# Transformer block on one core: block-diagonal q and k written by DMA instead of VectorE, loop unrolled, engine orders replaced

## The diff under test

- "blkq" and "blkk" move from VectorE to SyncE: each becomes 16 DMA copies of 8 partitions (one head each) from qT or kT into the diagonal of `qblk` or `kblk`, which are zeroed once at the start. That is 64 DMA issues a pair, with a semaphore for each tile and half.
- All steps are unrolled; the hardware loop and the `sem_inc` marks that belong to it are gone.
- All ORDER tables and BANK are new. The store, the V copies and the block copies have lags 7, 4 and 3 in SyncE's table.

```diff
 PE_ORDER = (
-    (1, "qk", 1), (2, "main", 0, 1), (1, "qk", 2), (2, "nmT", 1), (0, "lnT", "ffn1"), (2, "main", 0, 2), (1, "qk", 3),
-    (2, "main", 1, 0), (2, "pv", 0), (0, "gate", "ffn1", 0), (3, "lnT", "ffn2"), (2, "main", 1, 1), (0, "up", "ffn1", 0),
-    (0, "gate", "ffn1", 1), (2, "main", 1, 2), (3, "gate", "ffn2", 0), (0, "gate", "ffn1", 2), (1, "max", 0, 0),
-    (2, "pv", 1), (0, "up", "ffn1", 1), (3, "gate", "ffn2", 1), (3, "up", "ffn2", 0), (1, "max", 0, 1), (1, "v"),
-    (0, "up", "ffn1", 2), (2, "wo"), (1, "max", 0, 2), (3, "gate", "ffn2", 2), (0, "down", "ffn1"), (3, "up", "ffn2", 1),
-    (3, "up", "ffn2", 2), (1, "max", 1, 0), (2, "lnT", "gelu"), (3, "down", "ffn2"), (1, "max", 1, 1), (2, "w1", 0),
-    (1, "nmT", 0), (2, "w1", 1), (1, "max", 1, 2), (2, "w1", 2), (2, "w1", 3), (1, "main", 0, 0), (0, "lnT", "attn"),
-    (2, "w2"), (0, "qk", 0),
+    (3, "pv", 1), (4, "gate", "ffn2", 0), (4, "gate", "ffn2", 1), (4, "up", "ffn2", 0), (2, "max", 0, 0), (2, "v"),
+    (1, "up", "ffn1", 1), (3, "wo"), (1, "up", "ffn1", 2), (2, "max", 0, 1), (1, "down", "ffn1"), (4, "gate", "ffn2", 2),
+    (4, "up", "ffn2", 1), (2, "max", 0, 2), (4, "up", "ffn2", 2), (3, "lnT", "gelu"), (2, "max", 1, 0), (4, "down", "ffn2"),
+    (2, "max", 1, 1), (3, "w1", 0), (3, "w1", 1), (2, "nmT", 0), (2, "max", 1, 2), (3, "w1", 2), (3, "w1", 3),
+    (1, "lnT", "attn"), (2, "main", 0, 0), (3, "w2"), (1, "qk", 0), (1, "qk", 1), (0, "lnT", "ffn1"), (1, "qk", 2),
+    (2, "main", 0, 1), (1, "qk", 3), (2, "nmT", 1), (2, "main", 0, 2), (0, "gate", "ffn1", 0), (0, "up", "ffn1", 0),
+    (2, "main", 1, 0), (2, "pv", 0), (2, "main", 1, 1), (3, "lnT", "ffn2"), (0, "gate", "ffn1", 1), (2, "main", 1, 2),
+    (0, "gate", "ffn1", 2),
 )
...
 SP_ORDER = (
-    (3, "vdma"), (0, "load"), (4, "store"),
+    (7, "store"), (4, "vdma"), (3, "blkq", 0), (3, "blkk", 0), (3, "blkk", 1), (3, "blkq", 1), (0, "load"),
 )
 BANK = {
...
+        blkq_done = [count(f"blkq_done{s}", 16 * 16) for s in range(2)]
+        blkk_done = [count(f"blkk_done{s}", 16 * 16) for s in range(2)]
         v_full = count("v_full")
         vn_done = count("vn_done")
         vblk_done = count("vblk_done", 16 * 16)
...
-
-        def walk(eng, order, part):
-            def step(k, odd):
+
+        def walk(order, part):
+            for k in range(PAIRS + max(lag for lag, *_ in order)):
                 for lag, name, *which in order:
-                    i = k - lag
-                    if not isinstance(k, int) or 0 <= i < PAIRS:
-                        part(k, i, (odd + lag) % 2, name, *which)
-
-            depth = max(lag for lag, *_ in order)
-            loop_from = depth + 2 + depth % 2
-            for k in range(loop_from):
-                step(k, k % 2)
-            with eng.Fori(loop_from, PAIRS - 1, 2) as k:
-                step(k, 0)
-                step(k + 1, 1)
-            for k in range(PAIRS, PAIRS + depth):
-                step(k, k % 2)
+                    if 0 <= k - lag < PAIRS:
+                        part(k, k - lag, (k - lag) % 2, name, *which)
 
         block = ctx.enter_context(nc.Block())
 
...
-            def part(k, i, par, name):
+            def part(k, i, par, name, w=None):
                 if name == "load":
                     sp.wait_ge(x1_done.sem, x1_done.of(i - 2))
-                    sp.sem_inc(sync_passed.sem, 1)
                     sp.wait_ge(x_loaded.sem, x_loaded.of(i - 1))
-                    sp.sem_inc(sync_passed.sem, 1)
                     sp.dma_start(x_in[par][:], x_view[i]).then_inc(x_loaded.sem, 16)
-                    if is_first(i):
+                    if i == 0:
                         for tile, name in LOADS:
                             sp.dma_start(tile, a[name]).then_inc(loaded.sem, 16)
                 elif name == "vdma":
-                    if is_first(i):
-                        sp.wait_ge(blocks_set.sem, 4)
+                    if i == 0:
+                        sp.wait_ge(blocks_set.sem, 8)
                     sp.wait_ge(pv_done.sem, pv_done.of(i - 2))
-                    sp.sem_inc(sync_passed.sem, 1)
                     sp.wait_ge(vn_done.sem, vn_done.of(i))
                     blocks = vblk[par][:].rearrange("p (t b) j c -> p t b j c", t=NT)
                     for b in range(P // BLK):
                         for j in range(J):
                             sp.dma_start(blocks[BLK * j:BLK * j + BLK, :, b, j],
                                          vn[BLK * b:BLK * b + BLK, :, BLK * j:BLK * j + BLK]).then_inc(vblk_done.sem, 16)
+                elif name in ("blkq", "blkk"):
+                    src, to, done = (qT, qblk, blkq_done) if name == "blkq" else (kT, kblk, blkk_done)
+                    if i == 0:
+                        sp.wait_ge(blocks_set.sem, 8)
+                    if name == "blkq":
+                        sp.wait_ge(max_full.sem, max_full.of(i - 1, 3 * w + 3))
+                        sp.wait_ge(r_done.sem, r_done.of(i, 1))
+                    else:
+                        sp.wait_ge(main_full.sem, main_full.of(i - 1, 3 * w + 3))
+                        sp.wait_ge(r_done.sem, r_done.of(i, 2))
+                    for g in range(G):
+                        for j in range(J):
+                            own = slice(BLK * g + HD * j, BLK * g + HD * j + HD)
+                            sp.dma_start(to[w][own, :, j], src[par][own, w * T:(w + 1) * T].rearrange("p (b t) -> p b t", b=NB))\
+                                .then_inc(done[w].sem, 16)
                 elif name == "store":
                     sp.wait_ge(out_done.sem, out_done.of(i))
-                    sp.sem_inc(sync_passed.sem, 1)
                     sp.wait_ge(out_stored.sem, out_stored.of(i - 1))
-                    sp.sem_inc(sync_passed.sem, 1)
                     sp.dma_start(out_view[i], x2[par][:]).then_inc(out_stored.sem, 16)
 
-            walk(sp, SP_ORDER, part)
+            walk(SP_ORDER, part)
             sp.wait_ge(out_stored.sem, 16 * PAIRS)
 
...
                 pool.memset(nparts[n][:], 0.0).then_inc(blocks_set.sem, 1)
-            pool.wait_ge(blocks_set.sem, 4)
+                pool.memset(qblk[n][:], 0.0).then_inc(blocks_set.sem, 1)
+                pool.memset(kblk[n][:], 0.0).then_inc(blocks_set.sem, 1)
+            pool.wait_ge(blocks_set.sem, 8)
 
             def part(k, i, par, name, w=None):
                 if name == "rs":
...
                 elif name == "max":
-                    pe.wait_ge(blkq_done.sem, blkq_done.of(i, w + 1))
+                    pe.wait_ge(blkq_done[w].sem, blkq_done[w].of(i))
                     pe.wait_ge(r_done.sem, r_done.of(i, 2))
                     blocks = MAX_UNITS[c]
...
                                      (cosT, sinT)[w % 2].unsqueeze(1).to_broadcast([P, 2, T]), ALU.mult).then_inc(rot_done.sem, 1)
-                elif name in ("blkq", "blkk"):
-                    src, to, done = (qT, qblk, blkq_done) if name == "blkq" else (kT, kblk, blkk_done)
-                    if name == "blkq":
-                        ve.wait_ge(max_full.sem, max_full.of(i - 1, 3 * w + 3))
-                        ve.wait_ge(r_done.sem, r_done.of(i, 1))
-                    else:
-                        ve.wait_ge(main_full.sem, main_full.of(i - 1, 3 * w + 3))
-                        ve.wait_ge(r_done.sem, r_done.of(i, 2))
-                    for j in range(J):
-                        ins = ve.tensor_scalar(to[w][:, :, j], src[par][:, w * T:(w + 1) * T].rearrange("p (b t) -> p b t", b=NB),
-                                               head_rows[:, j:j + 1], None, ALU.mult)
-                    ins.then_inc(done.sem, 1)
                 elif name == "mx":
                     blocks = MAX_UNITS[c]
                     if c == 0:
```

More of the change, by code:

```diff
@@ L51 @@
-    (3, "up", "ffn2", 2), (1, "max", 1, 0), (2, "lnT", "gelu"), (3, "down", "ffn2"), (1, "max", 1, 1), (2, "w1", 0),
-    (1, "nmT", 0), (2, "w1", 1), (1, "max", 1, 2), (2, "w1", 2), (2, "w1", 3), (1, "main", 0, 0), (0, "lnT", "attn"),
-    (2, "w2"), (0, "qk", 0),
[6 rows of a table added]
+    (2, "main", 1, 0), (2, "pv", 0), (2, "main", 1, 1), (3, "lnT", "ffn2"), (0, "gate", "ffn1", 1), (2, "main", 1, 2),
+    (0, "gate", "ffn1", 2),
 )
 VE_ORDER = (
[3 rows of a table removed]
-    (3, "blkk", 0), (3, "mx", 1, 2), (3, "blkk", 1), (0, "stat", "ffn1"), (4, "x2"), (2, "rot", 0), (2, "rot", 1),
@@ L60 @@
-    (4, "stat", "ffn2"), (2, "rot", 2), (2, "rot", 3), (2, "blkq", 0), (3, "norm", 0), (1, "sg", "ffn1", 0),
-    (1, "mul", "ffn1", 0), (2, "blkq", 1), (2, "mx", 0, 0), (1, "sg", "ffn1", 1), (1, "sg", "ffn1", 2),
-    (4, "sg", "ffn2", 0),
+    (5, "mul", "ffn2", 2), (2, "stat", "attn"), (3, "mx", 1, 0), (5, "res", "ffn2"), (3, "mx", 1, 1), (3, "mx", 1, 2),
+    (0, "stat", "ffn1"), (4, "x2"), (2, "rot", 0), (2, "rot", 1), (2, "rot", 2), (2, "rot", 3), (4, "stat", "ffn2"),
[4 rows of a table added]
 )
 SC_ORDER = (
```

(75 more changed lines are left out.)

## The program it belongs to

```python
x = x + 0.5 * ffn(layernorm(x), w_gate, w_up, w_down)        # gated silu, hidden 384, int weights / 127
x = x + block(layernorm(x), ...)                             # 16 heads of 8, window 125, FFN 512 with exact gelu
x = x + 0.5 * ffn(layernorm(x), w_gate, w_up, w_down)

def block(x):
    h = layernorm(x) * norm1_w + norm1_b
    Q, K, V = h @ wq.T, h @ wk.T, h @ wv.T                   # per head, then rotary embedding on Q and K
    scores = Q @ K.T / sqrt(8) + mask                        # mask: 0 <= t - s < 125
    x = x + (softmax(scores) @ V) @ wo.T * ls1
    h2 = layernorm(x) * norm2_w + norm2_b
    return x + (gelu(h2 @ w1.T + b1) @ w2.T + b2) * ls2
```

## The kernel as it stood

| from the page or an answer of the trace | value |
|---|---|
| busy PE / DVE / ACT / POOL | 835.0 us (85%) / 602.0 (62%) / 449.0 (46%) / 422.4 (43%) |
| DMA q1, share of 16 engines | 55488 packets, 15.25 MB, 6.6% |
| L726 DVE, qblk and kblk, 256 instructions | median 348 ns each |
| L714 DVE rot, mean / L389 POOL add, mean | 681 ns / 1275 ns |
| L664 DVE stats_ffn<-x_in | 116.3 us idle before it, for DMA x_in |
| L317 SPq vblk<-vn, 256 issues | 585 / 601 / 1872 ns (min / median / max), 1.8 us to landing |
| SPq, first loads of the weights | one issue each 0.47 us (4.68, 5.15, 5.62 us) |

### Its profile

The page is one execution under the profiler, slowest core; times in us unless marked ns, Lnnn a source line. Parts: engine busy times, 40 slices in busy tenths (PEclk is TensorE's granted clock), DMA queues, the critical chain, the costliest instruction groups (busy, mean ns, idle before and its releaser), DMA issues. The chain is left out here.

```text
span 977.1 us, 31705 instructions
## 1 busy us (share of the span) xinstructions
PE 835.0 (85%) x12992; PEld 679.5 (70%) x12992; DVE 602.0 (62%) x1265; ACT 449.0 (46%) x720; POOL 422.4 (43%) x746
## 2 busy tenths in 40 slices
PE   2478899897998979899797989979798799998864
PEld 2356678686886868678685867758687687877753
DVE  5384768485674847567484756838466595857232
ACT  2215373635454353645535364453546437273531
POOL 4234463525454352545434254443535446361411
PEclk9787999899897989999897998999899999999897
DMA  4010100101000010100001010000101000000000
GB/s 130 11 20 6 24 2 13 24 2 34 3 21 15 9 27 3 34 3 20 15 11 25 3 34 3 17 19 3 34 2 23 14 15 11 15 12 15 10 12 11
DMA packets 55619, 17.24 MB, mean 18 GB/s; under 512 B 37696, under 2 KB 54848, under 8 KB 55488
## 3 DMA queue, kind: packets, MB, share of 16 engines
q1 hardware_dynamic: 55488, 15.25, 6.6%
HBM read 6.84 MB, written 4.19 MB: 11 GB/s over the span
## 5 line engine op out<-in xcount | busy, mean ns | idle before, releaser
L735 DVE TENSOR_REDUCE nm<-bx 128x12 f32<-128x1152 f32 (+2 forms) x96 | 157.5, 1640 | 30.8 <-PE bx L563 30.6
L467 ACT ACTIVATE pT<-bx 128x1872 f32<-128x1872 f32 (+2 forms) x96 | 117.4, 1223 | 78.7 <-PE bx L591 78.6
L450 ACT ACTIVATE th<-D 128x512 f32<-128x512 f32 x96 | 54.4, 598 | 176.8 <-PE D L485 176.3
L345 POOL TENSOR_TENSOR minus_mean_gelu<-mv_gelu,minus_one 128x4 f32<-128x4 f32 x16 | 3.2, 199 | 229.4 <-DVE mv_gelu L673 229.4
L603 PE MATMUL bo<-pT,vblk 128*32 128x156 f32 (+4 forms) x2048 | 99.6, 273 | 0.0
L740 DVE RECIPROCAL rden<-bo 128x256 f32<-128x256 f32 x32 | 56.3, 1758 | 67.9 <-PE bo L603 67.9
L591 PE MATMUL bx<-qT,kblk 32*128 32x156 f32 (+4 forms) x2048 | 95.2, 320 | 0.0
L603 PE MATMUL bo<-pT,fconst 128*32 128x156 f32 (+4 forms) x2048 | 93.6, 266 | 0.0
L533 PE MATMUL D<-wdown,act 128*128 128x128 f32 x768 | 91.3, 275 | 1.9 <-DVE act L689 1.9
L533 PEld LDWEIGHTS D<-wdown,act 128*128 128x128 f32 x768 | 89.2, 192 | 4.1 <-DVE act L689 2.9
L483 PE MATMUL D<-hT_attn,wqk 128*128 128x512 f32 x64 | 36.6, 572 | 61.0 <-DVE x L709 42.8
(11 more groups left out here) (131 smaller groups left out, 1919.3 us busy)
## 6 DMA issues: line engine op xcount, KB each, us to landing
x_in<-in_x SPq DMA_DIRECT2D x16, 256.0 KB, 2.9
vblk<-vn SPq DMA_DIRECT2D x256, 16.0 KB, 1.8
out_y<-x SPq DMA_DIRECT2D x16, 256.0 KB, 2.3
bconst<-in_bconst SPq DMA_DIRECT2D x1, 575.0 KB, 4.9
w<-in_w SPq DMA_DIRECT2D x2, 256.0 KB, 6.1
wqkv<-in_wqkv SPq DMA_DIRECT2D x1, 320.0 KB, 3.6
fconst<-in_fconst SPq DMA_DIRECT2D x1, 276.0 KB, 4.6
gate_i<-in_w_gate SPq DMA_DIRECT2D x1, 192.0 KB, 2.4
```

The source lines that it names most:

```text
L450: sc.activation(th[SIDE[w]][:, (CH * par + c) % 2], bd[BANK["gate", w, c]][:], ACT.Tanh, scale=0.5)\
L467: sc.activation(pT[w][:, :, at:at + wide], bxv[:, :, 0:wide], ACT.Exp, scale=HD ** -0.5).then_inc(exp_done.sem, 1)
L735: ve.tensor_reduce(nm[w][:, blocks[0]:blocks[-1] + 1].rearrange("p b g -> p g b"), bxv[:, :, 0:wide].rearrange("p g (b c) -> p g b c", b=l ...
```

## A guess before measuring

TensorE bounds the kernel before; after the change a cycle through 64 SyncE issues sets a 62.5 us step. 15 steps of 6.3 us more add 95 us to 978.5, giving 1073 us, range 935 to 1130.

## Timing with the edit

Slower: a run takes 27.1% more time than it did.

The changed kernel took 1242.51 us (1240.38 to 1246.77, 4 runs) against 978.12 us (976.65 to 980.13): a ratio of 1.2707, 95% interval 1.2662 to 1.2752, so 264 us slower. The profiled execution took 1240.38 us, with a span of 1238.6 us. It lies outside the forecast range of 935 to 1130 us.

A forecast was written before the change was run, and what follows sets the result against it.

The forecast's parts named there:

- the right cycle: Max product of half 1 waits for the last q copies, whose first waits for the next q projected behind it; 62.5 us.
- TensorE's stretch: On TensorE, from the max product of half 1 to the end of the next pair's q projection: 17.9 us.
- the 64 issues: SyncE's block copies per pair, inside the cycle: 0.60 us each gives a 60.1 us cycle, 0.69 us gives 65.9.
- the step of 62.5 us: Predicted pipeline step after the change, 6.3 us more than before, over 15 steps: 95 us.
- the old step: One pipeline step of the kernel before, between two bursts of V copies: 56.2 us, TensorE busy about 52.
- The end of the kernel: After the last step: the forecast's sum has no term here, only 15 steps of 6.3 us more.
- The clock: On TensorE: new gaps drop the clock and lengthen the cycle further; products had gone from 0.40 to 0.63 us after idling.
- What was to be given back: TensorE's gaps: unrolling and the new order can return at most 55 us.
- the wait for x2: TensorE waits 42.8 us as VectorE adds x2 late, the next input load being behind the V burst in SyncE's queue.
- the loop's edges: TensorE's 12.0 us of issue wait, taken to come from the hardware loop and removable by unrolling.
- beside the path: VectorE's 256 removed copies of 0.35 us, 90 us in all, were claimed not to lie on the limiting path.
- The other side: SyncE's 8-partition copies issue every 0.47 us, cycle 52 us, TensorE paces, gaps go: about 925 us; faster had 0.27.

## Looking back

### Why the prediction named the right cycle and missed its size

**The main cause.** The kernel became 264 us slower because the block-diagonal copies became 64 DMA issues a pair, one after the other in SyncE's queue, at 0.73 to 0.76 us each (46.8 to 48.4 us), inside a cycle: the max product of half 1 waits for the last of them, and the next pair's q, which the first of them waits for, is projected by TensorE only behind that product. TensorE stood still for 305 us before that product, 17 to 19 us in nearly every step. With the copies back on VectorE and all else of the change kept the kernel took 919.3 us (ratio to before 0.941); with 32 issues in place of 64 and the same bytes (16 rows a copy, which mixes heads), 913.0 us, one run; with the 32 issues for q put first, 1063.4 us, also one run.

**Direction and mechanism: right.** The prediction said slower, at 0.70, by this cycle, and described it as TensorE's stretch from the product to the projection, the rotation, the add, 64 issues and the landing. A step of 69.4 us in the middle of the trace is 19.1 us from the product to the projection's end, 2.2 for rotation and add, 46.8 for the issues and 1.3 from the end of the last issue to the next product. TensorE's stretch was taken from the old order, as 17.9 us; the new order has nearly the same (17.6 us without the gap), which the prediction did not look up: that part was luck.

**The term that failed: the 64 issues, and with them the step of 62.5 us.** The prediction added 21.7 us for everything but the issues to 64 issues: 60.1 us with the V copies' median issue (0.60 us), 65.9 us with 0.69 us. It took 62.5, which leaves 40.8 us for the issues. They took 47.5 us in the mean, which left the forecast 101 us short over 15 steps. The median duration of an issue leaves out the 0.04 us from one issue to the next and the few issues of over 1 us, and a copy of 8 rows issues slower than the V copies of 32 rows (0.686 against 0.60 us). The bursts of 16 V copies, 0.69 to 0.76 us an issue, were the better guide, and the prediction had them among its rows. The rest of the cycle came to 23.0 us in the mean in place of 21.7, another 19 us over 15 steps.

**One step from the middle stood for all fifteen.** The prediction took the old step as 56.2 us, from one pair of bursts. The first q copy of the first pair started at 48.48 us and that of the last at 869.56, so the mean over 15 steps is 54.7 us; the first two, 39.4 and 47.5 us, are short because the pipeline is still filling. In the changed kernel, the first issue of the first pair is at 47.48 and that of the last at 1105.38: 70.5 us. The steps thus cost 15 x 15.8 = 237 us, where 15 x 6.3 = 95 us were forecast: 120 us of the difference lie in the new step (70.5 against 62.5), 22 us in the old (54.7 against 56.2).

**The end of the kernel was put at nothing.** From the last pair's first q copy to the end the kernel before needed 107.5 us and the changed one 133.2. There are 16 pairs and so 16 gaps, and the last, of 18.2 us, lies behind the fifteenth step. 237 + 25.7, less 1.0 at the start, is the 261.5 us by which the span grew.

**The clock: right in kind, and not in the sum.** The prediction said that new gaps would drop the clock and lengthen the cycle, but its sum has no term for it. Behind a gap in the middle TensorE was granted 0.68 for 6 us, and the 24 products of "max" took 1.46 us in place of 0.81. The stretch from the product to the projection's end took 19.1 us, against 17.6 us in the kernel with the copies on VectorE (576.93 to 594.49), so about 1.5 us in that step. The gap itself is more than ten times that.

**What was to be given back: right in size, but out of sight.** The prediction put the most that unrolling and a new order could return at 55 us, 42.8 from the wait for x2 and 12.0 from the loop's edges. Both waits are gone in the changed kernel but for 0.3 us, and with the copies on VectorE unrolling and the new orders are worth 57 us. The kernel before, unrolled alone, gained 17 us and lost its 12.0 us of issue. That the VectorE copies lie beside the path also held: with them the kernel took 919.3 us, and with 32 DMA issues in their place 913.0 us (one run), so 65 us less of VectorE's busy time (582.8 against 518.3) go with some 6 us of the time.

**The other side.** The prediction gave 925 us if a copy of 8 rows issued every 0.47 us, as the first loads do. It issued every 0.73 us or more. The end of that branch, TensorE pacing at some 52 us a step, is what the runs without the gap show.

### What to carry over

Before many small DMAs replace an engine's copies, count the issues in one queue, multiply by the start-to-start spacing of a burst in the trace (not by the duration of one issue), and hold the sum against two things: the step, for the queue as a whole (here 80 issues and two transfers took 59 us, where TensorE alone needs 52), and every cycle that runs through the last of them. Engine busy time that is taken away beside the path buys little (here some 6 us for 65); a queue's serial time inside a cycle is paid in full, and the consumer that closes the cycle should find its copies first in the queue. Steps are measured over many periods, the filling ones too, and the last pass through the cycle is counted too.

### What the runs showed of the hardware

- The price of an issue on SyncE depends on the copy's form, and not on its bytes: a median of 0.38 to 0.45 us for the input loads and the stores of 128 rows and 256 KB, 0.60 us for a copy of 32 or of 16 rows (128 packets of data, 16 KB), 0.69 us for 8 rows (64 packets, 8 KB), 0.62 us for 2 rows (16 packets, 2 KB). Why 8 rows cost more than 16 was not tried.
- With 64 small copies in a row the issue (46.8 us) and not the landing (the product started 1.3 us behind the last issue) was the price; a copy cost 0.60 to 0.69 us to issue. The Trainium skill, "DMA: Bandwidth & Descriptors", section "Anatomy of one DMA — SWDGE (gpsimd) path", puts the fixed price of a DMA almost wholly into completion and calls sequencer dispatch about 50 ns. That is told for DMAs that GpSimd issues, and no run here issues one so; for the small copies in SyncE's queue the measured issue is twelve times that figure or more.
- More than twice the packets (129216 in place of 55488) moved by the DMA engines did no harm that shows: at 12.7% of their time the kernel took 913.0 us.
